# Shared expert products moved, one mask product per head, first loads signalled apart, in a two-layer decoder kernel

### Which function is being tuned?

```python
# layer 0, branch 2 (state space): its first product
x = jnp.einsum('ed,bld->bel', in_proj_w, hidden_states)      # hidden_states = ctx_1024
...
# layer 1, branch 1 (16 heads of 16): scores under a causal mask
scores = jnp.einsum('bhqd,bhkd->bhqk', q, k) / np.sqrt(HEAD_DIM).astype(np.float32)
causal = jnp.tril(jnp.ones((S, S), dtype=bool))
scores = jnp.where(causal, scores, -jnp.inf)
attn = jax.nn.softmax(scores, axis=-1)
...
# layer 1, branch 3 (8 experts, 128 places each, and one shared expert)
xd = jnp.zeros((E * C, d), x.dtype).at[flat].set(xt, mode='drop')
h = jax.nn.silu(jnp.einsum('ecd,edh->ech', xd, W1)) * jnp.einsum('ecd,edh->ech', xd, W3)
oe = jnp.einsum('ech,ehd->ecd', h, W2).reshape(E * C, d)
out = jnp.take(oe, jnp.minimum(flat, E * C - 1), axis=0)
out = out * (gate * keep.astype(x.dtype))[:, None]
shared = jax.nn.silu(xt @ sw1) * (xt @ sw3) @ sw2
return (out + shared).reshape(b, sl, d)
```

### What was edited?

Three separate edits. The two `sh2` steps of the second half of the tokens leave their place ahead of the expert transposes and stand behind the last expert, on TensorE and on VectorE; the first half stays. In the attention scores a head's three blocks of 128 keys change places in the bank, so that the two blocks on the diagonal are neighbours and one product adds the mask to both; the maxima and exponentials read the new places. The load of `ctx_t` is split into the columns of sequence 0 and the rest, and the first product, the first exponential and the first vector operation wait for three loads under a signal of their own, `ld_in`, instead of all five.

```diff
-        loads = dict(ld_ssm=5, ld_attn0=3, ...
+        loads = dict(ld_in=3, ld_ctx_t=1, ld_ssm=2, ld_attn0=3, ...
@@ TensorE
             def ssm_front(b):
                 cols = slice(b * S, (b + 1) * S)
-                pe.wait_ge(*loaded("ld_ssm"))
+                pe.wait_ge(*loaded("ld_ctx_t" if b else "ld_in"))
                 ps = psum.take(pe, "xin", b)
...
                 yield
                 yield
+                pe.wait_ge(*loaded("ld_ssm"))
                 ps = psum.take(pe, "bc", b)
...
                 for r, ps in zip(rows, pair):
-                    mm(ps[:, 0:P], q_feat[r, g, 0:P], k_feat[r, g, 0:P], start=True, stop=False)
+                    mm(ps[:, 0:2 * P], q_feat[r, g, P:S], k_feat[r, g, :], start=True, stop=False)
+                for r, ps in zip(rows, pair):
+                    mm(ps[:, 2 * P:3 * P], q_feat[r, g, 0:P], k_feat[r, g, 0:P], start=False, stop=False)
                 for ps in pair:
-                    mm(ps[:, 0:P], ident_bf[:, :], mask_qk[:, :], start=False, stop=True)
-                for r, ps in zip(rows, pair):
-                    mm(ps[:, P:3 * P], q_feat[r, g, P:S], k_feat[r, g, :], start=True, stop=False)
-                for ps in pair:
-                    mm(ps[:, 2 * P:3 * P], ident_bf[:, :], mask_qk[:, :], start=False,
-                       stop=True).then_inc(*psum.filled.inc())
+                    mm(ps[:, P:3 * P], ident_bf[:, :], mask_qk[:, :].unsqueeze(1).broadcast_to([P, 2, P]),
+                       start=False, stop=True).then_inc(*psum.filled.inc())
...
+                for t in range(0, 4, 2):
+                    if hf == 0:
+                        shared_out(hf, t)
+                    yield
+
+            def shared_out(hf, t):
                 pe.wait_ge(*loaded("ld_ws2"))
                 for c in range(3):
                     pe.wait_ge(*x_psum.empty("sh3", hf, c))
-                for t in range(0, 4, 2):
-                    ps = psum.take(pe, "sh2", hf, t)
...
+                ps = psum.take(pe, "sh2", hf, t)
+                for i in range(2):
+                    for c, (c0, m) in enumerate(HC):
+                        ins = mm(ps[:, i * D:(i + 1) * D], hs[0:m, c, (t + i) * P:(t + i + 1) * P],
+                                 ws_2[0:m, c, :],
+                                 start=(c == 0), stop=(c == 2))
+                ins.then_inc(*psum.filled.inc())
...
@@ end of the TensorE program, behind the loop over the experts
+            for t in range(0, 4, 2):
+                shared_out(1, t)
@@ VectorE: first wait, score maxima, and the adds of the shared products
-            v.wait_ge(*loaded("ld_ssm"))
+            v.wait_ge(*loaded("ld_in"))
...
-                        V.tensor_reduce(neg_max[:, g % 2, j:j + 1], ps[:, 0:P], AX.X, ALU.max,
+                        V.tensor_reduce(neg_max[:, g % 2, j:j + 1], ps[:, 2 * P:3 * P], AX.X, ALU.max,
...
-                        V.tensor_reduce(neg_max[:, g % 2, 4 + j:5 + j], ps[:, P:3 * P], AX.X, ALU.max,
+                        V.tensor_reduce(neg_max[:, g % 2, 4 + j:5 + j], ps[:, 0:2 * P], AX.X, ALU.max,
...
+            def shared_out(hf, t):
+                b = 2 * hf + t // 2
+                v.wait_ge(*sg[f"xd_scattered{b}"].nth(1, 16))
+                ps = psum.get(v, "sh2", hf, t)
+                xt = T2(x_tok, b).rearrange("p a b -> p (a b)")
+                V.tensor_tensor(xt, xt, ps[:, :], ALU.add).then_inc(*psum.drain("sh2", hf, t).inc())
...
@@ ScalarE
-            act.wait_ge(*loaded("ld_ssm"))
+            act.wait_ge(*loaded("ld_in"))
...
-                A(p_qk[:, g % 2, j, :], ps[:, 0:P], ACT.Exp,
+                A(p_qk[:, g % 2, j, :], ps[:, 2 * P:3 * P], ACT.Exp,
...
@@ SyncE
-            load(in_pt, a["in_pt"], "ld_ssm")
-            load(ctx_t[:, :], a["ctx_t"], "ld_ssm")
-            load(ssm_p[:, :, :], a["ssm_p"], "ld_ssm")
+            load(in_pt, a["in_pt"], "ld_in")
+            load(ctx_t[:, 0:S], a["ctx_t"][:, 0:S], "ld_in")
+            load(ssm_p[:, :, :], a["ssm_p"], "ld_in")
             load(x_pt, a["x_pt"], "ld_ssm")
             load(dt_pt, a["dt_pt"], "ld_ssm")
+            load(ctx_t[:, S:T], a["ctx_t"][:, S:T], "ld_ctx_t")
```

More of the change, by code:

```diff
@@ L382, in decoder @@
         o_psum = Banks(ctx, nc, "o_psum", 1)
-        names = """ld_attn0 ld_ssm ld_const ld_moe0 ld_x ld_rope ld_attn1 ld_w13 ld_w2 ld_shared ld_route
+        names = """ld_in ld_ctx_t ld_attn0 ld_ssm ld_const ld_moe0 ld_x ld_rope ld_attn1 ld_w13 ld_w2 ld_shared ld_route
             ld_ws2
@@ L432, in decoder @@
         block = ctx.enter_context(nc.Block())
-        loads = dict(ld_ssm=5, ld_attn0=3, ld_const=4, ld_x=1, ld_moe0=7, ld_mask=1, ld_ctx=1,
+        loads = dict(ld_in=3, ld_ctx_t=1, ld_ssm=2, ld_attn0=3, ld_const=4, ld_x=1, ld_moe0=7, ld_mask=1, ld_ctx=1,
                      ld_rope=1, ld_attn1=3, ld_w13=2, ld_w2=1, ld_shared=2, ld_route=5, ld_ws2=1)
@@ L1217, in shared @@
                 for t in range(0, 4, 2):
[L1218 to L1222, removed]
-                    yield
+                    if hf == 0:
+                        shared_out(hf, t)
+                    yield
+            def shared_out(hf, t):
[4 more added lines that the diff above has]
+                V.tensor_tensor(xt, xt, ps[:, :], ALU.add).then_inc(*psum.drain("sh2", hf, t).inc())
             run_layers(ssm_front=ssm_front, attn0=attn0, ssm=ssm, moe0=moe0, attn1=attn1, fold=fold, xattn=xattn,
@@ L1359, in shifted_exp @@
                 ps = psum.get(act, "s1", b, 4 * g + j)
-                A(p_qk[:, g % 2, j, :], ps[:, 0:P], ACT.Exp,
+                A(p_qk[:, g % 2, j, :], ps[:, 2 * P:3 * P], ACT.Exp,
                   bias=neg_max[:, g % 2, j:j + 1]).then_inc(*sg["act_step"].inc())
-                A(p_qk[:, g % 2, 4 + 2 * j:6 + 2 * j, :].rearrange("p a b -> p (a b)"), ps[:, P:3 * P], ACT.Exp,
+                A(p_qk[:, g % 2, 4 + 2 * j:6 + 2 * j, :].rearrange("p a b -> p (a b)"), ps[:, 0:2 * P], ACT.Exp,
                   bias=neg_max[:, g % 2, 4 + j:5 + j]).then_inc(*psum.drain("s1", b, 4 * g + j).inc())
```

### What does the profiler show before the change?

How to read it: one execution, slowest core, us unless ns; L and a number is a source line. 1 busy time by engine, 2 the same in 40 slices (tenths; PEclk the granted TensorE clock), 3 DMA queues, 4 the chain that set the end, 5 groups by cost and what they waited for, 6 DMA issues and landing times.

```text
span 684.9 us, 9645 instructions
## 1 busy us (share of the span) xinstructions
PE 592.6 (87%) x3204; PEld 439.3 (64%) x3204; DVE 452.1 (66%) x1241; ACT 429.3 (63%) x1103; POOL 102.6 (15%) x100
## 2 busy tenths in 40 slices
PE   3578885689879999978999997999999999999960
PEld 1324453356657877656787685877787888756960
DVE  2699998997798889986678885553335323463116
ACT  2745555557659877886797995748774878531210
POOL 0001001102224022241022222000002000120015
PEclk9759996685899999799999999999999999999995
DMA  7232780102132112210111100000003600052013
GB/s 254 74 75 77 249 251 4 30 17 59 35 84 62 47 40 59 50 55 16 32 47 55 47 9 1 0 7 1 1 1 136 283 1 1 17 207 70 25 46 115
DMA packets 32369, 45.20 MB, mean 66 GB/s; under 512 B 5528, under 2 KB 27824, under 8 KB 31664
## 3 DMA queue, kind: packets, MB, share of 16 engines
q1 hardware_dynamic: 31120, 41.74, 19.5%
q0 software_dynamic: 768, 2.10, 1.0%
q10 hardware_dynamic: 432, 0.75, 0.4%
HBM read 41.30 MB, written 4.33 MB: 67 GB/s over the span
## 4 chain that ended last, share of the span: by engine, by line
PE 58%; DVE 3%; ACT 2%; issue 1%; POOL 1%; DMA 1%; POOLq 0%; DVEq 0%; ACTq 0%
PE o_psum L712 8%; PE psum L721 7%; PE psum L730 7%; PE psum L745 7%; PE psum L739 3%; PE psum L817 3%; PE psum L785 3%; PE psum L592 2%; PE psum L796 2%; PE psum L466 2%; PE psum L824 2%; PE psum L606 2%; PE psum L652 1%; PE psum L588 1%; PE psum L458 1%
## 5 line engine op out<-in xcount | busy, mean ns | idle before, releaser
L1261 ACT ACTIVATE arena_two<-psum 128x256 f32<-128x256 f32 (+1 forms) x240 | 103.1, 446 | 75.3 <-PE psum L721 27.6
L989 DVE TENSOR_TENSOR_SCAN state<-decay,drive 128x512 f32<-128x512 f32 x64 | 78.8, 1232 | 0.2 <-ACT decay L1337 0.2
L1151 DVE CUSTOM_DVE_ANT_0 arena_two<-psum,arena_two 128x256 f32<-128x256 f32 x128 | 49.0, 420 | 37.7 <-PE psum L730 37.1
L1566 POOL TENSOR_TENSOR y_sum<-y_sum,state 128x512 f32<-128x512 f32 x42 | 56.7, 1349 | 106.8 <-DVE state L997 106.3
L730 PE MATMUL psum<-ctx_t,arena_two 128*128 128x256 f32 x256 | 67.5, 386 | 5.6 <-ACT arena_two L1261 5.5
L745 PE MATMUL psum<-xx_feat,arena_two 128*128 128x256 f32 x256 | 66.2, 381 | 3.2 <-ACT xx_feat L1261 3.2
L712 PE MATMUL o_psum<-arena_two 128*128 128x256 f32 x256 | 67.4, 386 | 1.7 <-ACT arena_two L1261 1.6
L721 PE MATMUL psum<-arena_two 128*128 128x256 f32 x256 | 66.7, 383 | 2.0 <-ACT arena_two L1261 1.8
L1455 ACT ACTIVATE arena_two<-arena_two 128x256 f32<-128x256 f32 x128 | 63.6, 502 | 2.0 <-DVE arena_two L1151 2.0
L1337 ACT ACTIVATE decay<-delta,a_neg 128x255 f32<-128x255 f32 x128 | 58.2, 511 | 8.8 <-DVE state L989 8.4
L1439 ACT ACTIVATE arena_two<-arena_two 128x256 f32<-128x256 f32 x128 | 57.8, 503 | 5.4 <-DVE arena_two L1142 5.4
(11 more groups left out here) (213 smaller groups left out, 1059.3 us busy)
## 6 DMA issues: line engine op xcount, KB each, us to landing
bc_all<-bc_dram SPq DMA_DIRECT2D x128, 128.0 KB, 3.0
arena_one<-in_w SPq DMA_DIRECT2D x2, 2816.0 KB, 16.4
arena_two<-in_w SPq DMA_DIRECT2D x1, 3072.0 KB, 10.4
arena_two<-in_wx_q SPq DMA_DIRECT2D x8, 256.0 KB, 4.2
arena_two<-in_wx_o SPq DMA_DIRECT2D x8, 256.0 KB, 4.9
arena_one<-in_x_t SPq DMA_DIRECT2D x1, 1024.0 KB, 6.1
x_tok<-in_x SPq DMA_DIRECT2D x1, 1024.0 KB, 8.0
delta<-xd_dram SPq DMA_DIRECT2D x1, 1024.0 KB, 5.3
```

The costliest lines, as they stand in the source:

```text
L989: V.tensor_tensor_scan(state[:, k % NSTATE, :, :].rearrange("p e s -> p (e s)"), decay[:, k % NB, :, :].rearrange("p e s -> p (e s)"), dri ...
L1151: V.tensor_tensor_reduce(px[:, j, qt, :], ps[:, qt * S:(qt + 1) * S], mask_add[:, b, :], -XSCALE, 3e38, ALU.add, ALU.min, x_nmax[:, j, qt: ...
L1261: return A(dst, src, ACT.Copy).then_inc(*(signal or sg["act_step"]).inc())
L1566: G.tensor_tensor(y_sum[:, :, :], state[:, (k - 1) % NSTATE, :, :] if i == 4 else y_sum[:, :, :], state[:, k % NSTATE, :, :], ALU.add).the ...
```

### How fast was the old version?

| what | value |
|---|---|
| time before, median of 3 runs | 685.92 us (684.51 to 695.95) |
| the profiled execution: its own time, its span | 686.68 us, 684.9 us |
| PE busy | 592.6 us (87% of the span) |
| DVE, ACT, POOL busy | 452.1 us (66%), 429.3 us (63%), 102.6 us (15%) |
| share of the chain that ended last: PE, DVE, ACT | 58%, 3%, 2% |
| mean granted TensorE clock | 0.919 of full speed; 5 to 6 tenths in three of the 40 slices of the span |
| `xd_tok` load, issue to landing | 5.3 us (1,024 KB) |

### What did the forecast say?

The prediction took TensorE to bound the kernel wherever the change acts. Its terms, 5.5 (shared products) + 3.5 (masks) + 1.8 us (start), came to near 10.8 us saved: 675 us, range 671.5 to 680.

### Did it help?

The edit saved 2.4% of the run time.

The kernel after takes 670.27 us (median of 6 runs, 669.41 to 672.03) beside 687.52 us for the kernel before, measured with it (6 runs, 684.51 to 695.95). The ratio is 0.9756, with a 95% interval of 0.9718 to 0.9795: 2.4% faster, some 17 us. Over 13 further runs the kernel before had a median of 685.43 us, so about 15 us is the careful reading. The profiled execution took 669.88 us with a span of 668.1 us; its mean granted clock was 0.929 (0.919 before).

The account below looks back on a forecast made before the run.

Parts of the forecast that it names:

- the term for the attention scores: Attention masks: one wide mask per head saves only a fixed part, 0.11 us per pair, 3.5 us over 32 pairs.
- The shared products: Ahead of the expert transposes: moving two steps starts the expert chain 5.5 us sooner, the products hidden behind the last expert.
- The start: First product: waiting for three loads instead of five brings it about 1.8 us earlier, most of which carries through.
- The granted clock: TensorE work: one more slice of 17 us at lowered clock lasts about 14 us longer; kernel ends near 689 us.

### Why the prediction missed

The forecast was 675 us in a range of 671.5 to 680; the kernel took 670.27 us. The direction held, and two of the three terms were roughly right; the term for the attention scores named the wrong cause and was less than half of what came. Taken one at a time, the three edits measured 5.2 us (shared products), 7 to 8 us (scores) and 2.4 us (first loads), together some 15 us.

**The main cause: the order of the score products, not the merged mask.** The prediction read a fixed part of 0.05 us into each product and took 3.5 us for 64 masks saved. (Two heads are scored together, as a pair, and there are 32 pairs; a mask is a product with an identity that adds the causal mask.) The runs put it elsewhere. With both masks left apart but the order of the change kept, the kernel took 670.74 us, so the merging is worth nothing that can be measured. With this order alone in the kernel before, the time went from 685.43 to 678.33 us. With the masks apart and one of them set between the wide and the narrow scores, the kernel after went to 684.47 us, part of which goes with a lower clock.

What costs is the change between products on 16 rows (the scores of one head) and products on all 128 rows (the masks, and everything around): four matmul records of 128-column scores take 0.42 us behind a full-height product and 0.22 us behind other score products; two masks take 0.22 us behind scores and 0.11 us behind masks. That is 0.31 us for a round trip into the 16-row form and out of it, and the change leaves one per pair of heads where there were two.

It is not the type of the numbers. The masks are bfloat16 and the scores float32, but the wide scores (four records of 256 columns) take the same 0.63 us behind the masks, in the kernel before, as behind float32 transposes, in the kernel after; and in the routing of the kernel after a bfloat16 product starts 0.11 us after the last float32 transpose on all rows and columns, as one transpose does after another. The weight loads show the break: in the kernel after the first one of the narrow scores starts at 472.42 us, 0.21 us ahead of its product, while the wide scores still run; in the kernel before, behind a transpose, it starts at 482.86 us together with its product, after 0.17 us without a weight load.

The price of a change of form can also be read in the kernel before at the cross attention, where four products follow either transposes on the whole array (L652) or the products on 32 columns of the attention (L665; chain of waits):

```profile
479.88 0.88 PE psum L652 x8
480.76 0.86 PE o_psum L712 x4
...
489.99 0.22 PE psum L665 x8
490.21 1.06 PE o_psum L712 x4
```

The same four products take 0.20 us more where the form of the products changes ahead of them. The Trainium skill states a cause in TensorEngine Tiling (Array Packing), section Key Properties: "Changing tiling mode (not just tile) drains the TensorE". This case's traces agree that such a change costs time, with 0.2 us into the 16-row form and 0.1 us out of it; the weight load that starts late fits a drain, but no run here isolates one.

**Where the reading of the rows failed.** The prediction fitted a line through two groups, 0.42 us for four matmul records of 128 columns and 0.63 us for four of 256, and gave the constant to each single one. The slope was right: 0.05 us for 128 columns. The constant of about 0.2 us belonged to the group, once, for entering it. Four times 0.05 us is the 0.22 us that the kernel after shows. The forecast 0.11 us per pair did come off the masks, 0.33 us where there were 0.44, but two masks in a row give the same, so it was not the merging.

**Not all of 32 x 0.31 us arrives.** The order is worth 7 to 8 us of 9.9. The lead of the kernel after on the one before, taken instruction by instruction on VectorE, grew by 2.6 us in the attention of the last sequence, the full amount for 8 pairs; in that of the third it grew by 1.1 us, at full clock as well. There the chain of waits of the kernel after leaves TensorE for ScalarE (copies L1273, exponentials L1372 and L1374):

```profile
378.49 0.97 ACT arena_one L1273 x2
379.46 0.26 ACT arena_one L1372
379.71 0.36 ACT arena_one L1374
380.08 0.26 ACT arena_one L1372
380.34 0.37 ACT arena_one L1374
```

The copies and exponentials of ScalarE end last here, so what TensorE saves beyond that becomes waiting.

**The shared products.** The prediction expected 5.5 us from moving them behind the last expert and their time hidden behind the last stores and gathers. The expert transposes began 5.0 us earlier relative to the work ahead of them, and with this part put back the kernel took 675.45 us, 5.2 us more. The load of the expert tokens took 6.0 instead of 5.3 us, and the transposes wait for it; in the trace that accounts for the missing half microsecond. The last add ended 1.0 us before the gathered rows came, as forecast.

**The start.** The estimate of 1.8 us for waiting for three loads instead of five was low: the first product began at 3.59 instead of 6.68 us, since the third load had landed then. With the five loads put back it began at 6.00 us and the kernel took 672.65 us, 2.4 us more. In the kernel before with the new order of scores alone, the first product began at 6.08 us behind the same five loads, so some 0.6 of the 3.1 us are the spread of the loads and not the edit.

**The granted clock.** The prediction named a further fall of it as the way to a slower kernel; none came: the kernel after had 0.920 to 0.929. (Its count of slow slices was low as well: the page before shows 5 or 6 tenths in four of the 40 slices and again in the last, not in three.) Runs of the kernel before with a mean clock of 0.923 took 684 to 685.4 us and those at 0.911 to 0.915 took 689 to 691 us, so 0.01 of mean clock goes with some 4 to 5 us. The kernel after took 672.0 us at 0.920, 669.4 us at 0.922 and 670.0 us at 0.924, beside 685.8 us at 0.920 and about 685 us at 0.923 before: 14 to 15 us apart at the same clock. The rest of the 17 us between the medians of the first comparison lies in three runs of the kernel before at 689 us and more, whose clock is not on record; in other runs such times went with 0.911 to 0.915. The two profiled runs differ in single stretches, such as 0.60 before and 0.73 after around the attention of the first sequence. Whether a part of the change moved it there was not settled.

### What carries over to other kernels?

Products that use a part of TensorE's rows should stand together, and full-height products such as masks added by an identity behind all of them: count the changes of form, not the products. For products on a part of the columns the rows of the cross attention say the same, but no run here moved them. A constant fitted through groups of products is a cost per group until a row shows a group that follows its own kind. Where a tail waits for a store and a gather, work that nothing else needs yet can fit behind it, as 5.4 us of products did here in 7 us; look at what then binds ahead of it, here the load of 6.0 us.

### What was not expected of the hardware?

A mask of 128 columns in bfloat16 behind another mask takes 0.055 us (0.11 us for two), half of what it takes behind the 16-row products, and one of 256 columns brings nothing over two of 128 in a row. With the masks apart, exchanging two short steps in each pair of heads, with the same products, moved the kernel from 670.74 to 684.47 us, more than the 9.9 us that the 32 pairs can add; the mean granted clock was 0.920 to 0.928 with the masks together and 0.898 to 0.915 with one between, and what links the two is open.
